# Halved first loads of X, fp32 score products, and two W tiles on ScalarE's queue

### What does this kernel compute?

```python
# cond: 32 batches, x is (32, 128, 2048)
h   = gelu(cond @ W0 + b0); h = gelu(h @ W1 + b1)
att = softmax(h @ W2 + b2)                       # (32, 8)
agg_w = einsum('bk,koi->boi', att, weight)       # one 128x128 matrix per batch
y   = einsum('boi,bih->boh', agg_w, x) + (att @ bias_k)[:, :, None]
# ffn on rows of y (2048 long)
dots = softmax(y @ centroids.T / 0.1)            # 64 clusters
hits = dots > 0.01
dense = y @ ffn_weight.T + bias                  # 2048 x 2048
out = x + where(any(hits, 1)[:, None] & any(hits, 0)[assignments][None, :], dense, 0)
```

### Which lines change?

Three parts. The first two units of X are loaded, summed and split in two halves each (before: unit 0 in quarters and a half), all first loads of X go ahead of the rest of SyncE's list, W's first tile is no longer cut in halves, and W tiles 0 and 1 are issued by ScalarE. The warm-up products of TensorE are gone. The scores' turn and mix use plain fp32 operands in place of a rounded part and a remainder.

```diff
-FIRST_X = [(0, 0, 2), (0, 2, 4), (1, 0, 4), (0, 4, 8), (1, 4, 8)]
-WARM = 9
+FIRST_X = [(0, 0), (1, 0), (0, 1), (1, 1)]
...
 # SyncE
-            load_first_w(0)
-            load_first_x(0)
-            load_first_w(1)
-            load_first_x(1)
-            load_w(0, 1)
+            load_first_x(0, 0)
+            load_first_x(1, 0)
             load_w(0, 2)
-            load_first_x(2)
             load_w(0, 3)
-            load_first_x(3)
+            load_first_x(0, 1)
             sp.dma_start(packed[:, :], small_in).then_inc(small_in_done, 16)
             load_w(0, 4)
-            load_first_x(4)
+            load_first_x(1, 1)
...
 # ScalarE
-            split_first_w(0)
-            split_first_x(0)
-            split_first_w(1)
-            split_first_x(1)
-            split_w(0, 1)
-            split_first_x(2)
+            half, cols = W_BLOCKS[0][0]
+            for kt in range(2):
+                nc.scalar.dma_start(raw_of((0, kt, 0)), w[half, cols, kt, :, :]).then_inc(w_in[RAW_PLAN[0, kt, 0][0]], 16)
+            split_w(0, 0)
+            split_first_x(0, 0)
+            split_w(0, 1)
+            split_first_x(1, 0)
...
-                nc.scalar.copy(dt_hi[:, :], dots_ps).then_inc(dt_hi_ready, 1)
+                nc.scalar.copy(dots[:, :], dots_ps).then_inc(dots_ready, 1)
...
-                nc.scalar.copy(xc[:, :, 0, :], xc_ps).then_inc(xc_hi_ready, 1)
+                nc.scalar.copy(xc[:, :, :], xc_ps).then_inc(xc_ready, 1)
...
 # VectorE: at the beginning
-            add_first_x(0)
-            add_first_x(1)
-            split_first_x(0)
-            split_first_w(0)
-            split_first_w(1)
-            split_first_x(1)
+            add_first_x(0, 0)
+            split_first_x(0, 0)
+            split_w(0, 0)
+            add_first_x(1, 0)
             split_w(0, 1)
-            add_first_x(2)
-            split_first_x(2)
+            split_first_x(1, 0)
...
 # VectorE: split_dots and split_xc are gone, and in find_hits
-                                                   in1=sc_ps[:, i, 0:NC], op0=ALU.mult,
-                                                   op1=ALU.add).then_inc(scores_begun, 1)
-                dve.wait_ge(scores_begun, 2 * pair + 2)
-                nc.vector.tensor_tensor(scores[:, :, :], scores[:, :, :], sc_ps[:, :, NC:2 * NC],
-                                        ALU.add).then_inc(scores_ready, 1)
+                                                   in1=sc_ps[:, i, :], op0=ALU.mult,
+                                                   op1=ALU.add).then_inc(scores_ready, 1)
...
 # TensorE
-                    for part in (dt_hi, dt_lo):
-                        last = nc.tensor.matmul(xc_ps[:, i, :], part[:, i * P:(i + 1) * P], stacked_r[:, :],
-                                                start=(part is dt_hi), stop=(part is dt_lo))
+                    last = nc.tensor.matmul(xc_ps[:, i, :], dots[:, i * P:(i + 1) * P], stacked[:, :], start=True, stop=True)
...
-                    nc.tensor.matmul(sc_ps[:, i, :], agg[:, slot, 0, :], xc[:, i, :, :].rearrange("p a c -> p (a c)"),
-                                     start=True, stop=False)
-                    last = nc.tensor.matmul(sc_ps[:, i, 0:NC], agg[:, slot, 1, :], xc[:, i, 0, :], start=False, stop=True)
+                    last = nc.tensor.matmul(sc_ps[:, i, :], agg_w[:, slot, :], xc[:, i, :], start=True, stop=True)
...
-            for _ in range(WARM):
-                nc.tensor.matmul(z_of(2)[:, 0, 0:P], ones[:, :], ones[:, :], start=True, stop=True)
```

More of the change, by code:

```diff
@@ L170 @@
 RS_AT = SCORED[RS_PAIR] + 17
-FIRST_X = [(0, 0, 2), (0, 2, 4), (1, 0, 4), (0, 4, 8), (1, 4, 8)]
-FIRST_X_SUM_AT = {1: 3, 5: 4}
-FIRST_X_SPLIT_AT = {3: 3, 7: 4}
-WARM = 9
+FIRST_X = [(0, 0), (1, 0), (0, 1), (1, 1)]
+FIRST_X_SUM_AT = {1: (0, 1), 5: (1, 1)}
+FIRST_X_SPLIT_AT = {3: (0, 1), 7: (1, 1)}
 def x_index(n, which):
@@ L192, in x_count @@
 def x_count(n):
-    return n + 4
+    return n + 3
 def x_sums(n):
-    return n + 4 if n < EARLY else n + 4 - EARLY
-def w_count(ph, kt):
-    return KH * ph + kt + 2
+    return n + 3 if n < EARLY else n + 3 - EARLY
 def w_sums(ph, kt):
@@ L320, in adaln_ffn_kernel @@
         att_bc = sb_early("att_bc", [P, B * K], F32)
-        agg_w = sb_early("agg_w", [P, P], F32)
+        agg_w = sb_early("agg_w", [P, AGG_RING, P], F32)
         h1 = sb_early("h1", [P, B], F32)
@@ L325, in adaln_ffn_kernel @@
         att_diag = sb_early("att_diag", [B, B * K], F32)
-        dt_hi = sb_early("dt_hi", [P, 2 * P], F32R)
-        dt_lo = sb_early("dt_lo", [P, 2 * P], F32R)
-        xc = sb_early("xc", [P, 2, 2, NC], F32R)
+        dots = sb_early("dots", [P, 2 * P], F32)
+        xc = sb_early("xc", [P, 2, NC], F32)
         stacked = sb_early("stacked", [P, NC], F32)
-        stacked_r = sb_early("stacked_r", [P, NC], F32R)
         c_sum = sb_early("c_sum", [P, NC], F32)
@@ L361, in adaln_ffn_kernel @@
         xc_ps = e_ps[:, 1, 0:2 * NC].rearrange("p (b c) -> p b c", b=2)
-        sc_ps = e_ps[:, 1, P:3 * P].rearrange("p (b c) -> p b c", b=2)
+        sc_ps = e_ps[:, 1, P:2 * P].rearrange("p (b c) -> p b c", b=2)
         csum_ps = e_ps[:, 1, 3 * P:3 * P + NC]
@@ L372, in adaln_ffn_kernel @@
         rowsum_dram = nc.dram_tensor("rowsum_all", [ROWS // 2, P], F32, kind="Internal").ap()
-        x_first_in = [[sem(f"x_first_in{i}_{which}") for which in range(2)] for i in range(3)]
-        w_first_in = sem("w_first_in")
+        x_first_in = [sem(f"x_first_in{i}") for i in range(4)]
         x_in = [sem(f"x_in{i}") for i in range(X_RING)]
@@ L421, in adaln_ffn_kernel @@
         dx_used = sem("dx_used")
-        dt_hi_ready = sem("dt_hi_ready")
-        dt_lo_ready = sem("dt_lo_ready")
+        dots_ready = sem("dots_ready")
         xc_made = sem("xc_made")
-        xc_hi_ready = sem("xc_hi_ready")
-        xc_lo_ready = sem("xc_lo_ready")
+        xc_ready = sem("xc_ready")
         scores_made = sem("scores_made")
-        scores_begun = sem("scores_begun")
         scores_ready = sem("scores_ready")
@@ L452, in adaln_ffn_kernel @@
         stacked_ready = sem("stacked_ready")
-        stacked_r_ready = sem("stacked_r_ready")
         cluster_id_ready = sem("cluster_id_ready")
@@ L576, in load_x, with load_first_x @@
                     sp.dma_start(x_raw[:, index % X_RING, :], xT[group, half, u, :, :]).then_inc(x_in[index % X_RING], 16)
-            def load_first_x(i):
-                n, first, end = FIRST_X[i]
+            def load_first_x(n, h):
                 for which, (group, half) in enumerate(X_BLOCKS[0]):
                     slot = x_index(n, which)
[L583 to L590, removed]
+                    signal = x_in[slot] if h else x_first_in[slot]
+                    sp.dma_start(x_raw[:, slot, BANKS[h]], xT[group, half, n, :, BANKS[h]]).then_inc(signal, 16)
             def wait_raw_free(key):
@@ L605, in wait_raw_free @@
                 else:
-                    sp.wait_ge(w_lo_ready, w_count(before[0], before[1]))
+                    sp.wait_ge(w_lo_ready, KH * before[0] + before[1] + 1)
             def load_w(ph, kt):
@@ L789, in split_x, with split_first_x @@
                 nc.scalar.copy(x_hi[:, n % S_RING, :], x_of(n)).then_inc(x_hi_ready, 1)
[L791 to L798, removed]
+            def split_first_x(n, h):
+                act.wait_ge(x_summed, FIRST_X.index((n, h)) + 1)
+                nc.scalar.copy(x_hi[:, n, BANKS[h]], x_of(n)[:, BANKS[h]]).then_inc(x_hi_ready, 1)
             def split_w(ph, kt):
@@ L840, in split_dots_x @@
                 if pair == 0:
-                    act.wait_ge(x_summed, 3)
+                    act.wait_ge(x_summed, 2)
                 if i >= 2:
@@ L847, in split_dots_x, with copy_dots @@
                 nc.scalar.copy(to, of.rearrange("p b (k t) -> p b k t", k=CHUNK)).then_inc(dx_hi_ready, 1)
-            def split_dots(pair):
+            def copy_dots(pair):
                 act.wait_ge(dx_used, 4 * pair + 4)
@@ L852, in split_dots, with copy_xc @@
                     act.wait_ge(xc_made, pair)
-                nc.scalar.copy(dt_hi[:, :], dots_ps).then_inc(dt_hi_ready, 1)
-            def split_xc(pair):
+                nc.scalar.copy(dots[:, :], dots_ps).then_inc(dots_ready, 1)
+            def copy_xc(pair):
                 act.wait_ge(xc_made, pair + 1)
@@ L876, in _ @@
                 if at in FIRST_X_SPLIT_AT:
-                    split_first_x(FIRST_X_SPLIT_AT[at])
+                    split_first_x(*FIRST_X_SPLIT_AT[at])
                 if at == 7:
@@ L905, in _ @@
                 if at in DT_AT:
-                    split_dots(DT_AT[at])
+                    copy_dots(DT_AT[at])
                 if at in XC_AT:
-                    split_xc(XC_AT[at])
+                    copy_xc(XC_AT[at])
                 if at - 2 in HITS_AT:
@@ L934, in add_x, with add_first_x, split_first_x @@
                                         ALU.add if X_SIGN[n // UNITS] > 0 else ALU.subtract).then_inc(x_summed, 1)
```

(89 more changed lines are left out.)

4 lines of the change are left out of this document (removed).

### What does the profiler show before the change?

The page is one execution under the profiler, slowest core; times in us unless marked ns, Lnnn a source line. Parts: engine busy times, 40 slices in busy tenths (PEclk is TensorE's granted clock), DMA queues, the critical chain, the costliest instruction groups (busy, mean ns, idle before and its releaser), DMA issues.

```text
span 1414.4 us, 16858 instructions
## 1 busy us (share of the span) xinstructions
PE 1402.8 (99%) x6465; PEld 1165.4 (82%) x6465; DVE 1090.7 (77%) x1157; ACT 395.6 (28%) x504; POOL 86.7 (6%) x171
## 2 busy tenths in 40 slices
PE   8999999999999999999999999999999999999998
PEld 6888888888888788888888887888888888888887
DVE  5777769767766978988978987455678899897777
ACT  4445635554433212222111130111211122211111
POOL 0000000000000000000100001010000000000000
PEclk9999999999999999999999999999999999999999
DMA  8346744675447788987989987899977886777542
GB/s 287 141 173 246 287 190 143 224 260 193 172 144 261 287 293 317 342 321 272 328 288 345 370 317 287 303 336 392 366 276 253 296 318 214 285 260 281 205 143 77
DMA packets 113456, 370.92 MB, mean 262 GB/s; under 512 B 12624, under 2 KB 25824, under 8 KB 113376
## 3 DMA queue, kind: packets, MB, share of 16 engines
q1 hardware_dynamic: 90480, 286.47, 56.8%
q0 software_dynamic: 22896, 83.37, 15.4%
HBM read 281.70 MB, written 88.09 MB: 261 GB/s over the span
## 4 chain that ended last, share of the span: by engine, by line
PE 91%; DVE 4%; DMA 2%; issue 1%; ACT 1%; SPq 0%; DVEq 0%; ACTq 0%
PE z_ps L1390 80%; PE e_ps L1339 6%; PE e_ps L1298 4%; DMA x_raw<-in_xT 1%; DMA w_raw<-in_w_rows 0%; DMA w_raw<-in_w 0%; DVE dx_lo L1081 0%; PE e_ps L1315 0%; DVE agg_w L1138 0%; DVE w_lo L972 0%; DVE z_lo L993 0%; DVE c_raw L1134 0%; DVE c_buf L982 0%; DVE temp L1020 0%; DVE temp L1012 0%
## 5 line engine op out<-in xcount | busy, mean ns | idle before, releaser
L1390 PE MATMUL z_ps<-w_hi,x_hi 128*128 128x512 f32 (+1 forms) x1800 | 561.3, 392 | 2.6 <-ACT w_hi L808 1.2
L1390 PE MATMUL z_ps<-w_lo,x_hi 128*128 128x512 f32 (+1 forms) x1800 | 557.6, 390 | 1.2 <-DVE w_lo L953 0.7
L1390 PE MATMUL z_ps<-w_hi,x_lo 128*128 128x512 f32 (+1 forms) x1800 | 556.3, 389 | 0.0
L1390 PEld LDWEIGHTS z_ps<-w_lo,x_hi 128*128 128x128 f32 x1800 | 338.5, 188 | 74.1 <-DVE w_lo L953 1.6
L1390 PEld LDWEIGHTS z_ps<-w_hi,x_lo 128*128 128x128 f32 x1800 | 338.9, 188 | 71.0
L1390 PEld LDWEIGHTS z_ps<-w_hi,x_hi 128*128 128x128 f32 x1800 | 332.1, 188 | 69.2 <-issue 3.3
L789 ACT CAST x_hi<-x_raw 128x1024 fp32r<-128x1024 f32 x80 | 84.3, 1054 | 617.9 <-PE z_ps L1390 592.5
L984 DVE TENSOR_TENSOR c_buf<-c_buf,z_ps 128x1024 f32<-128x1024 f32 x95 | 114.4, 1218 | 86.0 <-PE z_ps L1390 80.5
L1012 DVE TENSOR_TENSOR temp<-temp,e_ps 128x1024 f32<-128x1024 f32 x63 | 76.8, 1219 | 77.0 <-PE e_ps L1339 76.7
L960 DVE TENSOR_TENSOR x_lo<-x_raw,x_hi 128x1024 fp32r<-128x1024 f32 x80 | 97.6, 1219 | 4.2 <-ACT x_hi L789 4.2
L1081 DVE TENSOR_TENSOR dx_lo<-x_raw,dx_hi 128x1024 fp32r<-128x1024 f32 x64 | 78.1, 1220 | 24.3 <-ACT dx_hi L847 24.1
(11 more groups left out here) (127 smaller groups left out, 953.6 us busy)
## 6 DMA issues: line engine op xcount, KB each, us to landing
x_raw<-in_xT SPq DMA_DIRECT2D x188, 512.0 KB, 6.7
w_raw<-in_w SPq DMA_DIRECT2D x77, 512.0 KB, 6.2
c_buf<-partial_m SPq DMA_DIRECT2D x64, 512.0 KB, 5.2
fin<-in_x SPq DMA_DIRECT2D x64, 512.0 KB, 5.3
out<-fin POOLq DMA_DIRECT2D x63, 512.0 KB, 4.9
partial_m<-c_buf POOLq DMA_DIRECT2D x32, 512.0 KB, 3.2
w_raw<-in_w_rows SPq DMA_DIRECT2D x32, 512.0 KB, 6.9
partial_n<-c_buf POOLq DMA_DIRECT2D x32, 512.0 KB, 6.9
```

The costliest lines, as they stand in the source:

```text
L1390: last = nc.tensor.matmul(piece_z(c) if n == LAST else z_of(n)[:, c, :], xt[:, s, kt * P:(kt + 1) * P], wt[:, j % W_RING, cols], start=(kt ...
```

### What were the times without the change?

| what | value |
|---|---|
| runs | 1416.57 us median of 3 (1413.63 to 1417.46) |
| profiled execution | 1416.17 us, its span 1414.4 us |
| busy share of the span | PE 99%, PEld 82%, DVE 77%, ACT 28%, POOL 6% |
| chain that ended last | PE 91%, DVE 4%, DMA 2% |
| 0 to 8 us | PE 5.59 us busy, DVE 1.06, ACT 2.93, 170 GB/s |
| 8 to 16 us | PE 5.62 us busy, DVE 5.81, ACT 3.95, 404 GB/s |
| 16 to 24 us | PE 8.00 us busy, DVE 5.76, ACT 4.42, 408 GB/s |

### What did the forecast say?

The prediction took TensorE, busy for 99% of the span, to bound the kernel. It summed 1416.6 - 0.8 (beginning) - 1.2 (wait on the split dots) = 1414.6 us, range 1411.8 to 1418.0.

### What happened to the run time?

New time over old: 0.9981, so close to no change.

| | median, us | range, us | runs |
|---|---|---|---|
| before | 1415.02 | 1413.12 to 1418.00 | 13 |
| changed | 1412.43 | 1410.68 to 1413.03 | 13 |

The ratio is 0.9981, 95% interval 0.9973 to 0.9989: faster by 0.19%, about 2.7 us of 1415, and within the 0.3% that the prediction called no difference. The profiled execution took 1411.51 us, its span 1409.7 us. From here on "before" without a time means this median of 1415 us, and an effect in us is (1 - ratio) x 1415.

A forecast was written before the change was run, and what follows sets the result against it.

The forecast's parts named there:

- 1.2 for a wait: In the score path: TensorE's one wait on the split dots, 1.2 us, goes.
- TensorE bounds the kernel: Whole span: TensorE is busy for 99%; only the first 33 us and score-path waits or matmul time can move the end.
- The first product starts at 7.5 to 8.5 us: Start of the kernel: first product one to two us later than before, stream gapless from about 9.5 instead of 16.6.
- The beginning gains 0.8 us: First 33 us: the dots begin at about 32.3 us instead of 33.13, 0.8 us gained.
- sixteen steps of six products: TensorE's stream ahead of the first dots: sixteen steps of six products at 0.23 us are 22 us.
- a start near 7.5: Start of the stream: the first product's time, near 7.5 us, used in placing the first dots at about 32.3 us.
- 3 us of slow level and stalls: Stream ahead of the first dots: about 3 us lost to TensorE's slow clock level and stalls.
- The way to the other side: Start: X's first halves share transfers with two W tiles, land after 9 us; about 5 us net, 1421.5; slower 0.09.
- Why the tiles behind the first come earlier: Start, loads: the tiles behind W tile 0 come in whole and earlier, so the stream should be gapless from about 9.5 us.
- The nine warm-ups bring nothing: Start: warm-ups ended by 5.21 us and later products were still slow, so taking them away costs nothing.
- The scores: Turn and mix: fp32 records of 64 columns take 245 ns, rounded 276, no change; one wait of 1.2 us goes.

### Why the time came out a little under the forecast

The forecast was 1414.6 us, from 1416.6 less 0.8 for the beginning and 1.2 for a wait; measured were 1412.43 against 1415.02, 2.7 us less by the ratio. Of the 2.2 us between the forecast and 1412.43, 1.55 are the kernel before itself, which came to 1415.02 us with more runs, and about 0.6 the gain.

The main cause of the gain is the beginning, about two thirds of it: the first product came 2.17 us later, but from there to the first products of the scores, the dots, TensorE's gaps fell from 2.88 to 0.64 us and its busy time from 24.12 to 21.72. With the beginning alone changed, the kernel ran at 0.9987 of before (0.9978 to 0.9996), 1.8 us less; with the scores alone, at 0.9994 (0.9985 to 1.0003), 0.85 us. Together that is 0.9981, as measured. Within the beginning, the likeliest part is that first transfers in larger pieces bring in more bytes early; neither their order nor the second queue shows as a part. What remains without the larger pieces, about 1 us, no run takes apart.

- **TensorE bounds the kernel, and only the first 33 us and waits in the score path can move the end.** Held. VectorE's busy time fell from 1090.7 to 1077.3 us and gave nothing beyond one wait, on the dots' rounded part and remainder (the split dots): between the first and the last dots lay 386.8 us before and 385.6 after.
- **The first product starts at 7.5 to 8.5 us, the stream is gapless from about 9.5, the fast level comes 4 to 6 us earlier.** Held in the main: the first product at 8.30, gapless from 10.16 (0.7 late), and full clock, after half clock, from 14.9 against 19.7 us in the two profiles. The first halves of X, put at about 6 us, were summed from 6.90 on. The kernel before was gapless from 15.91 us, not only from 16.6. How much earlier the fast level comes differs from execution to execution: a kernel with the very beginning of before reached its first dots at 31.76 us, not 33.13.
- **The beginning gains 0.8 us.** This is the term that was mis-sized: 1.8 us timed alone, 2.47 us in the pair of profiles. The failed step is the count of "sixteen steps of six products", 22 us: the dots come into TensorE's list behind thirteen steps, 78 products, not behind all sixteen. With the eight small products among them these took 19.64 us in a run in which all were fast. The other terms were near: a start near 7.5 us was 8.30, and 3 us of slow level and stalls were 2.7, which gives the 30.66 us measured. The forecast's own terms, 7.5, 22 and 3, add up to 32.5, not to the 32.3 that it went on with.
- **The way to the other side, 5 us slower, if the first halves of X land after 9 us.** It didn't come: they were in use at 6.90 us. (1416.6 and 5 are 1421.6, not 1421.5.)
- **Why the tiles behind the first come earlier** was argued from their being whole, and the runs bear this out in size: by 14 us the kernel before had moved 3.80 MB, the changed one 4.51 (3.46 and 1.05 on the two queues). With W tiles 0 and 1 on SyncE's queue, large pieces moved 4.31 MB and ran at 0.9977; the same bytes in the same order cut into halves and quarters moved 3.82 MB and ran at 0.9987 (0.9978 to 0.9996). The bytes are clear: 3.79 to 3.82 MB in five profiles with small pieces, 4.31 to 4.51 in five with large ones. The 1.4 us between the two times is likely but not shown, as their intervals overlap. And the kernel with small pieces, with no more bytes than before, was still 1.8 us faster than before, 0.85 of it by the scores.
- **The order was no cause by itself.** Bringing unit 1's X forward in the kernel before made it 2.4 us slower (1.0017): W tile 1 was cast at 11.09 us, not 9.61, and VectorE still took the new X behind it; lower granted clocks in eight of its nine runs (0.993 to 0.997) can be part of the loss. With large pieces, putting that X back behind W tile 2 cost 0.2 to 0.7 us.
- **Nor was the second queue.** With both W tiles back on SyncE's queue the kernel took 1411.14 us (0.9977), no more than with ScalarE's queue, and its first product came at 7.36 us. The Trainium skill says in "DMA: Bandwidth & Descriptors", section "Issuing engines are not separate DMA queues", that transfers of all issuing engines end up on the same 16 DMA engines and interleave there. The runs agree: side by side with W tile 1, the first half of X was summed from 6.90 us on, behind W tile 0 alone from 5.96.
- **The nine warm-ups bring nothing, so taking them away costs nothing.** Held in the time: without them the kernel before ran at 1.0002 (0.9993 to 1.0011). The reason given was too simple: it said that the products stayed slow until 19.90 us. In that very profile they were fast at 12.94 and 14.75 us (0.63 and 0.70 us a pair) and slow again from 16.3 us, after waits of 1.18 and 0.47 us. In that execution the gaps were followed by 3.4 us of half clock; in another with the same beginning they were not.
- **The scores: fp32 records cost the same, and one wait of 1.2 us goes.** Held. The wait was 1.2, 0.9, 0.9 and 1.1 us in the four profiles with split dots and absent in the six without. Timed, 0.85 us, with an interval that reaches zero.

What stays open: how the 1.8 us of the beginning divide between fewer gaps and the earlier fast level, and between larger pieces and the rest of the change. The first dots move by 1.4 us between two executions of the same beginning (33.13 and 31.76 us), so single profiles can't divide it.

### What carries over to other kernels?

Where TensorE waits for its first operands, count the bytes landed by a given time before cutting loads finer: the first product that waited for a quarter of X came at 6.13 us, and at 7.36 on the same queue where it waited for a half, but the gaps and the slow clock behind it cost more than that (first dots at 33.13 and 30.09 us). When one transfer is moved ahead in a list, look also at the in-order lists of the engines that use it, or it arrives for nothing. And when a gain is summed over a stream, count the products from the program's list, not from the size of the stage.

### What did the runs show of the hardware?

- Short transfers moved less. At the beginning, SyncE issued a transfer about every 0.47 us, whatever its size: with pieces of 128 and 256 KB 3.82 MB had been moved by 14 us, with pieces of 256 and 512 KB, in the same order, 4.31 MB.
- The fast level can be lost while TensorE is at work. In the kernel before it fell at 16.3 us, in the middle of a product, with no gap behind the first product longer than 1.18 us, and came back at 19.7.
- The nine warm-ups ended at 5.21 us and left the first products sometimes slow, sometimes fast: one product took 0.80 us in the kernel before and 0.49 in the one with only the order changed, with the same instructions ahead of it. Sixteen, with a 1.18 us wait behind them, left all products fast, and that kernel ran at 0.9975 of before. The Trainium skill, "TensorE: Matmul & The Clock Gate", section "What's actually happening", says that the count of slow products varies from run to run of the same kernel. The profiles with equal beginnings agree: fast from about 14.9 us in the changed kernel, from about 13.2 with the beginning alone changed.
- The column of the granted clock reads 1.00 for the first 16 us of the kernel before, where pairs of products took 1.06 us. At the beginning of a trace the level has to be read from the products' own durations.
